# Row inverse of eight images as two single-rate products, with new job orders, in an eight-core image tower

## The diff under test

For images 8 to 15, ScalarE copies the scaled image into a tile of type fp32r (the high part), GpSimd subtracts that copy from the image into a second fp32r tile (the low part), and TensorE multiplies both parts by an fp32r copy of `row_inv`, adding them in PSUM. Images 0 to 7 keep the fp32 product. The job lists of all four engines have a new order; GpSimd gets two waits (`hold`). Two tiles now lie in older ones to make room, `square_junk` has one buffer in place of two, and the last image's normalisation counts on a semaphore of its own.

```diff
+TWO_PART_Z = range(8, IMAGES)
+        row_inv_r = sb("row_inv_r", [P, P], F32R)
+        yz_hi, yz_lo = sb("yz_hi", [P, 2, TILES, D], F32R), sb("yz_lo", [P, TILES, D], F32R)
-        square_junk = sb("square_junk", [P, 2, TILES, D])
+        square_junk = sb("square_junk", [P, TILES, D])
-        xo = sb("xo", [P, len(BACK_GROUPS), D])
+        xo = map_raw[:, :, :, :].rearrange("p j i c -> p (j i) c")[:, 0:len(BACK_GROUPS)]
-        c_wide = sb("c_wide", [P, KT, P // OWN, OWN])
+        c_wide = map_half[:, 0:KT, :].rearrange("p k (n q) -> p k n q", q=OWN)
+        def z_high(n):
+            return yz_hi[:, n % 2]
 # GpSimd
+            def split_z(n):
+                pool.wait_ge(z_high_done, n + 1 - TWO_PART_Z.start)
+                if n - 1 in TWO_PART_Z:
+                    full(pool, "Z", n - 1)
+                pool.tensor_tensor(yz_lo[:, :, :], yh[:, n % YH_RING], z_high(n).bitcast(F32), ALU.subtract)\
+                    .then_inc(z_low_done, 1)
+            def hold(n):
+                pool.wait_ge(dots_done, DOTS * n)
+                pool.memset(pool_spare[:, :], 0.0)
             haar(pool, "pool", 2)
+            hold(2)
             haar(pool, "pool", 3)
...
 # ScalarE
             def variances(n):
                 full(act, "Z", n)
+                if n:
+                    act.wait_ge(var_ready, n)
...
+            def take_z_high(n):
+                act.wait_ge(scaled, n + 1 - len(SCALED_ON_ACT))
+                if n - 2 in TWO_PART_Z:
+                    full(act, "Z", n - 2)
+                act.copy(z_high(n), yh[:, n % YH_RING]).then_inc(z_high_done, 1)
+            def copy_row_inv():
+                act.wait_ge(const_in, 16)
+                act.copy(row_inv_r[:, :], row_inv).then_inc(row_inv_set, 1)
...
 # VectorE, its first jobs
             tok_sums(0)
-            image_dots(2, 0)
             take_logits(0)
             split_wh(0)
             dve.wait_ge(const_in, 16)
             tok_weights(0)
+            image_dots(2, 0)
+            split_wh(1)
             image_dots(2, 1)
...
 # TensorE
+                if n in TWO_PART_Z:
+                    pe.wait_ge(row_inv_set, 1)
+                    pe.wait_ge(z_low_done, n + 1 - TWO_PART_Z.start)
+                    pe.matmul(bank("Z", n), row_inv_r[:, :], z_high(n).rearrange("p i c -> p (i c)"), start=True, stop=False)
+                    pe.matmul(bank("Z", n), row_inv_r[:, :], yz_lo[:, :, :].rearrange("p i c -> p (i c)"), start=False, stop=True)\
+                        .then_inc(full_sem("Z", n), 1)
+                else:
+                    pe.matmul(bank("Z", n), row_inv, yh[:, at].rearrange("p i c -> p (i c)"), start=True, stop=True)\
+                        .then_inc(full_sem("Z", n), 1)
 # the start and the end of TensorE's list
-    ("Y", 0), ("WARM", 4), ("ROWS", 0), ("MAP", 0), ("MAP", 1), ("MAP", 2), ("WARM", 8), ("Y", 1), ("WH", 0),
-    ("Y", 2), ("Y", 3), ("SUM", 0), ("WH", 1), ("WH", 2), ("Y", 4), ("Z", 0), ("WARM", 3), ("Y", 5), ("TX", 0),
+    ("Y", 0), ("WARM", 3), ("ROWS", 0), ("MAP", 0), ("MAP", 1), ("MAP", 2), ("WARM", 8), ("Y", 1), ("Y", 2),
+    ("WH", 0), ("WARM", 4), ("SUM", 0), ("WH", 1), ("Y", 3), ("Y", 4), ("WH", 2), ("Z", 0), ("TX", 0), ("Y", 5),
...
-    ("STATE", 13), ("G", 4), ("PUT_X", 14), ("STATE", 14), ("PUT_X", 15), ("STATE", 15), ("X", 4), ("WARM", 2),
-    ("CU", 0),
+    ("STATE", 13), ("PUT_X", 14), ("STATE", 14), ("X", 4), ("PUT_X", 15), ("STATE", 15), ("CU", 0), ("WARM", 2),
```

More of the change, by code:

```diff
@@ L489, in _ @@
             haar(pool, "pool", 5)
+            haar(pool, "pool", 6)
             reciprocal_std(0)
             reciprocal_std(1)
-            haar(pool, "pool", 6)
+            haar(pool, "pool", 7)
+            haar(pool, "pool", 8)
             keep_std(0)
-            keep_std(1)
             scale_bands(4)
             reciprocal_std(2)
-            haar(pool, "pool", 7)
+            haar(pool, "pool", 9)
+            keep_std(1)
+            reciprocal_std(3)
             keep_std(2)
-            haar(pool, "pool", 8)
@@ L500, in _ @@
-            reciprocal_std(3)
+            haar(pool, "pool", 10)
+            keep_std(3)
+            haar(pool, "pool", 11)
             reciprocal_std(4)
[L502 to L505, removed]
             scale_bands(5)
+            reciprocal_std(5)
+            own_features(0, OUTER)
             scale_bands(6)
             keep_std(4)
-            reciprocal_std(5)
-            own_features(0, OUTER)
+            haar(pool, "pool", 12)
@@ L511, in _ @@
+            haar(pool, "pool", 13)
             reciprocal_std(6)
+            scale_bands(7)
+            haar(pool, "pool", 14)
             keep_std(5)
-            haar(pool, "pool", 12)
-            scale_bands(7)
             keep_std(6)
-            haar(pool, "pool", 13)
+            own_features(0, INNER)
             reciprocal_std(7)
             scale_bands(8)
+            split_z(8)
             keep_std(7)
             scale_bands(9)
+            reciprocal_std2(0)
+            haar(pool, "pool", 15)
@@ L521, in _ @@
             reciprocal_std(8)
-            own_features(0, INNER)
-            haar(pool, "pool", 14)
-            reciprocal_std2(0)
+            split_z(9)
+            own_features(1, OUTER)
+            scale_bands(10)
+            keep_std(8)
             reciprocal_std(9)
-            scale_bands(10)
-            haar(pool, "pool", 15)
-            keep_std(8)
+            split_z(10)
+            own_features(1, INNER)
             scale_bands(11)
+            keep_std(9)
             reciprocal_std(10)
-            own_features(1, OUTER)
@@ L545, in _ @@
-            reciprocal_std(14)
-            keep_std(13)
-            keep_std(14)
[L548 to L552, removed]
+            keep_std(12)
+            split_z(13)
+            scale_bands(14)
+            split_z(14)
+            reciprocal_std(13)
+            keep_std(13)
+            reciprocal_std(14)
+            scale_bands(15)
+            own_features(2, OUTER)
@@ L553, in _ @@
+            own_features(2, INNER)
+            split_z(15)
+            own_features(3, OUTER)
+            reciprocal_std(15)
+            own_features(3, INNER)
+            reciprocal_std2(2)
+            hold(4)
+            keep_std(14)
             keep_std(15)
-            own_features(3, INNER)
             own_features(4, OUTER)
+            own_features(4, INNER)
             reciprocal_std2(3)
-            own_features(4, INNER)
             reciprocal_std2(4)
@@ L631, in variances @@
                 for i in range(TILES):
-                    last = act.activation(square_junk[:, n % 2, i, :], bank("Z", n)[:, i * D:(i + 1) * D], ACT.Square,
+                    last = act.activation(square_junk[:, i, :], bank("Z", n)[:, i * D:(i + 1) * D], ACT.Square,
                                           scale=D ** -0.5, accum_out=var[:, n % 2, i:i + 1])
@@ L664, in take_xt_hi @@
                 act.copy(x_own[:, :, n % 2, :], by_token[:, :, 0:S:CORES])
-                act.copy(xt_hi[:, :, :], bank("TX", n).rearrange("p (k t) -> p k t", k=KT)).then_inc(xt_hi_ready, 1)
+                act.copy(xt_hi[:, :, :], by_token).then_inc(xt_hi_ready, 1)
+            def take_z_high(n):
[6 more added lines that the diff above has]
+                act.copy(row_inv_r[:, :], row_inv).then_inc(row_inv_set, 1)
             def split_u_high(w):
@@ L731, in _ @@
             take_x(0)
+            take_y(5)
+            variances(1)
             split_wh(2)
             take_xt_hi(0)
-            take_y(5)
-            variances(1)
+            split_u_high(0)
+            tok_exps(1)
             take_x(1)
-            take_k(0)
-            tok_exps(1)
-            split_u_high(1)
+            take_y(6)
             take_xt_hi(1)
             scale_bands(2)
+            take_k(0)
+            take_y(7)
+            take_k(1)
+            variances(2)
@@ L742, in _ @@
             take_v(0)
-            take_y(6)
-            variances(2)
-            take_k(1)
+            scale_bands(3)
+            exps(0, 0)
             take_x(2)
-            scale_bands(3)
+            exps(0, 1)
+            take_v(1)
             take_xt_hi(2)
[L749 to L758, removed]
+            take_y(8)
@@ L759, in _ @@
             normalise(0, 0)
             normalise(0, 1)
+            exps(1, 0)
+            variances(3)
+            take_k(2)
+            take_y(9)
+            take_x(3)
+            normalise(1, 0)
+            take_xt_hi(3)
+            exps(1, 1)
+            take_v(2)
+            copy_row_inv()
+            tok_exps(2)
+            variances(4)
+            take_y(10)
+            take_probs_t(0, 0)
+            normalise(1, 1)
             take_x(4)
-            tok_exps(2)
-            exps(1, 0)
@@ L780, in _ @@
             variances(5)
-            split_u_mid(1)
-            normalise(2, 0)
-            exps(3, 0)
-            take_x(5)
-            split_u_high(2)
-            take_k(4)
-            take_v(4)
```

(350 more changed lines are left out.)

105 lines of the change are left out of this document (30 added, 75 removed), and 38 rows, old and new, of the table PE_PROGRAM.

## The program it belongs to

```python
# 1. three Haar levels, one softmax weight per detail band, inverse transform
for _ in range(3):
    cur, h, v, d = _dwt2(cur); details.append((h, v, d))
rec = cur * sigmoid(cur.reshape(B, -1) @ Wa + ba)[:, :, None]
for (h, v, d), (Wd, bd) in zip(reversed(details), det_params):
    w = softmax(stack([h, v, d]).reshape(B, -1) @ Wd + bd)
    rec = _idwt2(rec, h * w[:, 0], v * w[:, 1], d * w[:, 2])
# 2. attention on the layer-normed rows, causal, then Wo
h = rec + attn(_layernorm(rec), Wq, Wk, Wv, Wo)
# 3. a gated recurrence over the 16 images, from layer-normed h
c = sigmoid(xt @ wf.T + c @ uf.T + bf) * c + sigmoid(xt @ wi.T + c @ ui.T + bi) * tanh(xt @ wc.T + c @ uc.T + bc)
out = h + tanh(x @ wo.T + c_final @ uo.T + bo)
```

## The kernel as it stood

| what | before |
|---|---|
| time, median of 3 runs | 224.8 us (223.54 to 225.24) |
| profiled execution, own time | 224.42 us |
| its span, slowest core (cores 218.9 to 222.7) | 222.7 us |
| TensorE matmul busy | 197.5 us (89%) |
| VectorE busy | 167.6 us (75%) |
| ScalarE busy | 150.6 us (68%) |
| GpSimd busy | 116.7 us (52%) |
| chain that ended last | TensorE 67%, VectorE 10%, ScalarE 9%, GpSimd 7%, DMA 3% |

### One profiled run, no edit

One profiled execution on the slowest core, in us unless ns is written; L12 is line 12 of the kernel. 1 busy time (PEld: TensorE's weight loads), 2 busy tenths in 40 slices (PEclk: granted clock), 3 DMA queues, 4 the chain that ended last, 5 costly groups with the idle time before them and its releaser, 6 DMA issues.

```text
span 222.7 us, 7856 instructions; the slowest of 8 cores (218.9 to 222.7 us)
## 1 busy us (share of the span) xinstructions
PE 197.5 (89%) x2890; PEld 163.9 (74%) x2890; DVE 167.6 (75%) x864; ACT 150.6 (68%) x484; POOL 116.7 (52%) x265
## 2 busy tenths in 40 slices
PE   8386296799998999989999999999999999999870
PEld 8273273685675876868888878798879889899760
DVE  1389996797878989968899888876756668775354
ACT  2051148769879999779977987897969998411112
POOL 0199602789599849997139771366355610310003
PEclk9999769999969999999999999999999999999996
DMA  5999960000000000000000000000000000000003
GB/s 98 303 302 369 339 238 1 4 15 9 0 9 1 9 0 10 7 9 4 0 3 10 3 13 9 5 3 0 9 15 1 10 3 6 0 3 3 6 1 94
DMA packets 3957, 10.72 MB, mean 48 GB/s; under 512 B 848, under 2 KB 1872, under 8 KB 3664
## 3 DMA queue, kind: packets, MB, share of 16 engines
q1 hardware_dynamic: 3776, 9.97, 13.8%
q10 hardware_dynamic: 144, 0.26, 0.6%
HBM read 9.18 MB, written 0.52 MB: 44 GB/s over the span
## 4 chain that ended last, share of the span: by engine, by line
PE 67%; DVE 10%; ACT 9%; POOL 7%; DMA 3%; issue 3%; DVEq 0%; POOLq 0%
PE stage L1488 28%; PE stage L1555 5%; PE scores L1654 5%; PE scores L1629 4%; PE stage L1663 4%; DVE dot_junk L1006 4%; PE stage L1504 3%; DMA xin<-x_in_d 3%; PE small L1590 2%; PE stage L1563 2%; POOL yh L406 2%; PE small L1488 2%; PE stage L1681 2%; POOL rstd L419 2%; PE small L1591 2%
## 5 line engine op out<-in xcount | busy, mean ns | idle before, releaser
L1006 DVE CUSTOM_DVE_ANT_1 dot_junk<-yh,wmap 128x128 f32<-128x128 f32 (+1 forms) x144 | 45.6, 375 | 1.2 <-ACT yh L590 0.8
L406 POOL TENSOR_SCALAR yh<-yh,band_s 128x64 f32<-128x64 f32 (+2 forms) x48 | 33.2, 708 | 7.0 <-DVE y_mean L1086 7.0
L650 ACT ACTIVATE probs<-scores,neg_max 128x128 f32<-128x128 f32 x64 | 26.8, 443 | 0.4 <-DVE neg_max L1136 0.2
L1136 DVE CUSTOM_DVE_ANT_0 scores<-scores,const 128x128 f32<-128x128 f32 x64 | 21.3, 384 | 6.8 <-PE scores L1654 6.7
L658 ACT ACTIVATE probs<-probs,row_inv_sum 128x128 f32<-128x128 f32 (+1 forms) x60 | 24.3, 483 | 1.5 <-DVE row_inv_sum L1142 1.5
L417 POOL TENSOR_SCALAR var<-var 128x2 f32<-128x2 f32 x16 | 4.2, 263 | 39.6 <-ACT square_junk L632 35.1
L1488 PE MATMUL stage<-xt_hi,wh_hi 128*128 128x256 f32 x64 | 20.5, 321 | 1.1 <-DVE xt_lo L1155 1.1
L1504 PE MATMUL stage<-y,const 128*128 128x512 f32 x32 | 16.6, 605 | 3.6 <-DVE y L358 3.6
L1488 PE MATMUL stage<-wh_hi,xt_hi 128*128 128x256 f32 x64 | 19.5, 305 | 0.0
L1488 PE MATMUL stage<-xt_lo,wh_hi 128*128 128x256 f32 x64 | 18.5, 289 | 0.0
L1488 PE MATMUL stage<-xt_hi,wh_lo 128*128 128x256 f32 x64 | 18.4, 287 | 0.0
(11 more groups left out here) (174 smaller groups left out, 685.9 us busy)
## 6 DMA issues: line engine op xcount, KB each, us to landing
xin<-x_in_d SPq DMA_DIRECT2D x7, 512.0 KB, 18.9
w_rest<-rest_in_d SPq DMA_DIRECT2D x1, 1280.0 KB, 18.3
w_ffn<-ffn_in_d SPq DMA_DIRECT2D x1, 1024.0 KB, 23.4
map_raw<-maps_in_d SPq DMA_DIRECT2D x1, 768.0 KB, 9.2
qkv_raw<-qkv_in_d SPq DMA_DIRECT2D x1, 768.0 KB, 14.2
own<-xs SPq DMA_DIRECT2D x32, 16.1 KB, 1.8
xin<-x_in_d SPq DMA_DIRECT2D x2, 256.0 KB, 8.3
const<-second_in_d SPq DMA_DIRECT2D x1, 448.0 KB, 10.7
```

Of the source, the lines that this page charges most:

```text
L406: last = pool.tensor_scalar(yh[:, at, :, first:end], yh[:, at, :, first:end], band_s[:, n, b:b + 1], None, ALU.mult)
L650: act.activation(probs[:, n % 2, m, first:end], scores[:, m, first:end], ACT.Exp, scale=-1.0, bias=neg_max[:, j:j + 1], accum_out=row_sum[ ...
L1006: dve.tensor_tensor_reduce(junk, yh[:, at, :, first:end], weights, 1.0, 0.0, ALU.mult, ALU.add, level_dots[:, n, 0:1] if col == 9 else dot ...
L1136: last = dve.tensor_tensor_reduce(at, at, causal[:, first:end], 1.0, HIGHEST, ALU.add, ALU.min, neg_max[:, 2 * m + part:2 * m + part + 1])
```

## On the chip

Run time went up by 2.2%.

The changed kernel takes 228.64 us (median of 4 runs, 228.19 to 231.4) against 224.72 us (223.54 to 225.24): a ratio of 1.0222 with a 95% interval of 1.0168 to 1.0277. It is slower; the forecast was 221.4 us and faster. The profiled execution took 228.39 us, its slowest core 226.9 us.

A forecast was written before the change was run, and what follows sets the result against it. The prediction took TensorE to bound the kernel from about 60 to 205 us and summed 224.8 - 2.9 (split inverses) - 0.9 (earlier first logits) + 0.4 (new waits) = 221.4 us, range 218.0 to 225.5 us.

The forecast's parts named there:

- TensorE bounds the kernel from 60 to 205 us: TensorE, busy 28.53 of 30 us from 60 to 90 us, sets the time, so work saved there shortens the kernel.
- Eight split inverses save 0.36 us each, 2.9 us: Row inverses of images 8 to 15 on TensorE: about 0.50 us each in place of 0.86 us, 2.9 us together.
- ScalarE and GpSimd have room for 4.8 and 10 us more: From 120 to 150 us, busy 26.11 and 17.39 of 30 us, they can take eight copies and eight subtractions.
- The new orders gain 0.9 us ahead of the bound stretch and lose 0.4 us to new waits: First logits go ahead of further dot products early on, returning 0.9 us; new waits cost 0.4 us of the whole.
- The serial tail stays as it is: The serial tail was left unchanged, with no term in the sum.
- The strongest way to the other side: ScalarE, busy 27.70 of 30 us from 60 to 90 us, becomes the bound: 226.7 us; slower by over 1% had chance 0.14.

## Afterwards

### Why the prediction was wrong

The main cause: the new job orders lost more than the split gained. With the new orders and full-precision inverses throughout, the kernel took 230.33 us against 224.08 us for the kernel before beside it, 6.2 us more (ratio 1.0311); the split took back 1.7 us of it by the medians. The loss lies early, in waits of TensorE and in the clock behind them: between the transposes of image 0 and those of image 1 the changed kernel takes 12.6 us in place of 5.4. Milestones of TensorE on the slowest core, in us:

| | before | changed | new orders, no split | changed, early waits filled |
|---|---|---|---|---|
| first row inverse | 33.34 | 30.96 | 31.15 | 31.62 |
| transposes of image 1 | 43.07 | 47.89 | 47.95 | 44.90 |
| transposes of image 15 | 171.59 | 174.58 | 175.90 | 171.61 |
| end of the span | 222.7 | 226.9 | 228.2 | 223.9 |

- *TensorE bounds the kernel from 60 to 205 us, so work saved there comes off the end.* This held from 120 us on, where it is busy 29.59 of 30 us; from 60 to 90 us the new lists broke it (26.62 of 30 in place of 28.53), before any changed inverse ran.
- *Eight split inverses save 0.36 us each, 2.9 us.* The size of the work was right: with the split TensorE was busy 2.76 us less than the same orders without it. In time it brought 1.7 us by the medians, and 0.7 us by the traces of the eight cores between the transposes of images 1 and 15; TensorE rested 1.32 us between 90 and 150 us in place of 0.14.
- *ScalarE and GpSimd have room for 4.8 and 10 us more.* The durations came out nearly as forecast (0.64 and 1.28 us each), and in the changed kernel the longer way from scaling to inverse was hidden: no wait of TensorE from 90 to 180 us ends on one of the eight copies or subtractions. But room by busy share was not room in every list: in the old orders with five images split, the kernel took 228.0 us although its early part was no slower than before, because two subtractions on GpSimd and the waits that came with them brought the deviation of image 11, for which TensorE's transposes stand, at 135.60 in place of 131.78 us.
- *The new orders gain 0.9 us ahead of the bound stretch and lose 0.4 us to new waits.* This is the step that failed, in sign and size. The first inverse does come earlier, by 2.4 us on the slowest cores and 1.9 us in the mean of all eight; which of the new entries did it was not tested. But from there to the transposes of image 1 the changed kernel takes 16.9 us in place of 9.7, and the 7.2 us lost there are more than all the rest of the change returns. I read the first list entries as a gain and never went through what follows them: the transposes stand right behind the inverse whose normalisation they need, and the idle products and the forward product that had filled this wait are gone from it. The wait puts the transposes of image 0 no later (4.33 us behind the inverse, 4.35 before); the loss is in what stands behind them.
- *The serial tail stays as it is.* It was put at nothing without a look at its new order, and it lost 1.2 us: from the transposes of image 15 to the end the eight cores take 52.2 to 52.4 us in place of 51.0 to 51.1. What in it costs that was not tested.
- *The clock was not in the sum.* TensorE waited 3.24 us, then was granted 0.50 (1.2 GHz, the lower of its two levels) from 35 to 40 us and 0.84 from 28 to 60 us, against 0.95 before. With idle products in the three early waits, and no real job moved, the clock there reads 1.00 and the kernel takes 224.99 us in place of 228.64. So 3.65 us, more than the split saves, was the price of the clock behind these waits. The Trainium skill, "TensorE: Matmul & The Clock Gate", Part 1, puts it as: "the default state is throttled, and activity releases the throttle." The traces agree: 0.50 behind the wait, 1.00 when it is filled.
- *The strongest way to the other side was ScalarE as the bound, at 226.7 us.* The side was right and the cause was not: with the new orders kept and the split left out, its eight copies and subtractions included, the kernel was slower (230.33 us), not faster.

What stays open: with the early waits filled the kernel is still 0.4% above the kernel before (1.0008 to 1.008), although the split gives it 0.7 to 1.7 us. The rest of the new orders therefore costs some 1.6 to 2.6 us (224.99 + 0.7 or 1.7 - 224.08). The traces put it on the leg up to image 1, which takes 13.3 us even filled, and behind image 15, where the tail is 52.3 in place of 51.1 us. The filled leg is 3.6 us longer than before by the forward products of images 5 and 6, which the old list has elsewhere (about 1.8 us), and by the idle products in the second and third wait (about 2.1 us), with 0.2 us less of waits. Two attempts to take single waits out did not settle it: with two early entries put back (226.77 us) the wait moved from the normalisation (2.2 us left) to VectorE's dot products (3.3 us), and with the first attention sums taken earlier, in the filled kernel, 3.1 us won at image 6 were lost again at image 7, where GpSimd stood for a gather (226.43 us).

### What to carry to other kernels

A change that comes with new job orders is two changes: walk the new lists job by job from the first one, and ask at each entry of TensorE whether what it needs has had time to be made, before counting what the new arithmetic saves. Here a wait of TensorE cost the work that had stood in it, which came later, and then the slower clock behind it; 22 idle products in three such waits, with no real work moved, brought back 3.65 us. Idle products in an old list may be there for this: ask what they fill before moving them. Idle share on a helper engine does not say that a job fits (GpSimd was busy 54% when five subtractions in its old list cost 3.9 us): what matters is the place in its list, and which short job that TensorE waits for stands behind it.

### What the runs showed of the hardware

- A wait of 3.24 us was followed by a granted clock of 0.50 for the whole stretch from 35 to 40 us, in which a pair of products of 512 columns lasted 1.92 in place of 1.02 us. In the changed kernel a wait of 1.6 us, near 84 us, was followed by 0.57 from 84 to 88 us; in the kernel before, one of 1.80 us, near 37 us, by 1.00 from 38 to 44 us.
- Adding 22 products of ones in three waits made the changed kernel 3.65 us faster (228.64 to 224.99 us).
- The rounded type's product of 512 columns follows its predecessor by 0.23 us in the chain; the full-precision pair takes 0.86 us, so two rounded products cost 0.46 us, close to half.
- The cores of one execution of the same program differ in granted clock (0.969 to 0.982 in the kernel before) and in span: 218.9 us on the core at 0.982, 222.7 on one at 0.969. The clock is not all of it: three cores at 0.969 span 220.2, 221.6 and 222.7 us, and the first inverse starts between 30.50 and 33.34 us.
